# One block for the first two stages of a decoder kernel: the last group's tail moves into the first beats of the next stage

## The chip, the cores and the metric

The kernel runs on one core of a Trainium2 chip. The metric is the device time of one execution in microseconds (us); lower is better. Before and after are compared by medians of several runs, and one execution of each is taken with the hardware profiler. The core's engines are TensorE (PE in the profile, its weight loads PEld), VectorE (DVE), ScalarE (ACT), GpSimd (POOL) and SyncE (SP), which here only issues transfers. Each takes its own instructions in order and waits on counting semaphores.

## The reference

The input x has 64 sequences of 128 tokens of width 128. Three blocks follow one another, each ending in a layer norm over the width:

```python
x = _layernorm(x + _L0_attn_ref(x, ...))            # state-space block: projection, short convolution, scan over 128 steps, gate, projection
x = _layernorm(x + _L0_xattn_ref(x, ctx_1024, ...)) # slot attention over 77 context rows, 3 iterations, each with a GRU cell
x = _layernorm(x + _L0_ffn_ref(x, ...))             # 8 experts, each token goes to one
```

The tail of the first block for one group of tokens is: `y * silu(z)`, the output projection `@ W_out`, the residual, and the layer norm. The slot attention works on each sequence by itself: RMS norm of the slots, scores against the context, softmax over the slots, normalisation over the context, update, GRU. So the first sequences' slot attention needs nothing of the last sequences' state-space block.

## The kernel before

The 64 sequences form 16 groups of 4 sequences (512 tokens). Three stages run one after the other, all in fp32.

**State-space stage** (`mamba_stage`, lines 127 to 1027). It walks over the groups g = 0 to 15. Each group has 16 states; every state is scanned on VectorE, multiplied on GpSimd (`product`, line 414) and added up in PSUM by TensorE (`add_y`, line 898, which counts `y_added`). The tail of a group is spread by hand over the next group: `gated` (line 688, VectorE: y times the gate), `turn_y` and `turned` (lines 843 and 506, TensorE turns the product half by half, ScalarE copies it out), `project` (line 856, TensorE: four matmuls with `w_out`, two with `centre`, which subtracts the mean), `centred` (line 512, ScalarE: copy and square), `variance` (line 863, TensorE), `log_variance` and `root` (lines 518 and 522, ScalarE: logarithm and exponential for the root), and `normed` (line 695, VectorE, writes the group's slice of `x1T`). Group 15 has no group after it, so its tail stands by itself after the loop (lines 664 to 669, 772, 773 and 1020 to 1025). The stage also writes the projected context of each group (`kq_rows`, `vw_rows`) to DRAM. The stage is a block of its own: at its end (line 1027) all engines meet before any goes on.

**Slot stage** (`slot_stage`, line 1033). It opens a second block and reuses the same SBUF and PSUM. A unit is one iteration of one group; there are 48 units. They are run as a pipeline written out by hand: beat n of each engine's loop (lines 1418, 1526, 1726 and 1906) works on the first part of unit n (`ssq`, `mean_sq`, `root`, `scores`, `root_spread`, `maxima`, `exps`), the middle of unit n-1 (`den`, `den_spread`, `weights`) and the GRU of unit n-2 (`gate_hn`, `gate_h`, `gate_x` and so on). On TensorE the order of a beat is fixed: GRU of n-2, `den(n-1)`, `root_spread(n)`, more GRU, `den_spread(n-1)`, the rest of the GRU, `ssq(n+1)`, `scores(n+1)`. Ahead of beat 0 stand `ssq(0)`, `scores(0)`, and a small matmul with the router weights `w_r`. The four small weights `w_r`, `bih`, `bhh` and `b_r` are loaded by SP at the start of this stage (lines 1262 to 1268). VectorE begins the stage so:

```python
dve.wait_ge(w_in_place, 16 * 4)                      # L1716: all four small weights
dve.tensor_tensor(bias[:, 0:2], bih[:, 0:2], bhh[:, 0:2], ALU.add).then_inc(prep_v, 1)
...
dve.wait_ge(const2, 18)                              # L1724: all constants that GpSimd fills
for n in range(N + 1):
    if live(n):
        mean_sq(n)
```

GpSimd first fills 18 constants (lines 1312 to 1330). The first four groups' units (n = 0 to 3) read `x1T` of groups 0 to 3 only; group 15's slice is read by the last quarter of the units.

**Expert stage** (`expert_stage`, line 1946) shares the slot stage's block already; an engine enters it when it has finished its part before and the routing is known.

Of the kernel before, what the change touches and what calls it, by code (L numbers as in the profile page):

```python
# [12 lines left out]
P = 128  # L13
GB = 4
# [41 lines left out]


def build_program(nc, t, out):
    x, ctx_in = t["x"], t["ctx_1024"]
# [11 lines left out]
    with ExitStack() as stack:  # L71
# [17 lines left out]
        with ExitStack() as first_two:  # L89
            M = ctx_in.shape[1]  # L90
            x1T = first_two.enter_context(nc.sbuf_tensor("x1T", [P, NT], F32))
            whhT = first_two.enter_context(nc.sbuf_tensor("whhT", [P, 3 * P], F32))
            kq_rows = nc.dram_tensor("kq_rows", [NG, P, GB * M], F32).ap()
            vw_rows = nc.dram_tensor("vw_rows", [NG, GB * M, 3 * P], F32).ap()
            kq_stored = first_two.enter_context(nc.semaphore("kq_stored"))
            vw_stored = first_two.enter_context(nc.semaphore("vw_stored"))
            made = whhT, kq_rows, vw_rows, kq_stored, vw_stored
            with ExitStack() as stage:
                mamba_stage(nc, t, *places(nc, stage), x1T, ident, made, NG, NS, C, R)
            sem = places(nc, stack)[2]  # L100
            slot_over = sem("slot_over")
            block = nc.Block()
            blk = block.__enter__()
            with ExitStack() as stage:
                sb, psum, _ = places(nc, stage)
                slot_stage(nc, t, sb, psum, sem, blk, slot_over, x1T, ident, made, xs, pieces, tile_consts, base, base_start, e_index, NG)
        with ExitStack() as stage:
# [4 lines left out]

def mamba_stage(nc, t, sb, psum, sem, x1T, ident, made, NG, NS, C, R):

# [13 lines left out]
    SCALE = float(P) ** -0.5  # L128
    whhT, kq_rows, vw_rows, kq_stored, vw_stored = made
    w_in = sb("w_in", [P, 4 * P])  # L130
    w_conv = sb("w_conv", [P, KW, C * P])
# [6 lines left out]
    d_diag = sb("d_diag", [P, C, P])  # L138
    w_out = sb("w_out", [P, C, P])
    w_mean = sb("w_mean", [P, C])  # L140
    centre = sb("centre", [P, P])
    all_one = sb("all_one", [P, P])
    eps_col = sb("eps_col", [P, 1])

    x_tok = sb("x_tok", [P, GB, P])
    xdbl = sb("xdbl", [XW, T])
    xb = sb("xb", [P, 2, C, T])
    sz = sb("sz", [P, GB, C * P])
    relu = sb("relu", [P, C, T])
# [22 lines left out]
    kq_out = sb("kq_out", [P, GB * M])  # L172
    vw_out = sb("vw_out", [P, 3, 3 * P])
    yz = sb("yz", [P, GB, C, P])
    yzT = sb("yzT", [P, C, T])
# [104 lines left out]

    block = nc.Block()
    blk = block.__enter__()

    @blk.sync
    def _(sp):
# [168 lines left out]
    def _(act):  # L454
# [209 lines left out]
        read_unit(NG - 1, "V2")  # L664
        turned(NG - 1, 0)
        turned(NG - 1, 1)
        centred(NG - 1)
        log_variance(NG - 1)
        root(NG - 1)

    @blk.vector
    def _(dve):
# [98 lines left out]
        over_groups(group)  # L771
        gated(NG - 1)
        normed(NG - 1)

    @blk.tensor
    def _(pe):
# [244 lines left out]
        add_y(NG - 1, 1, NS - 1)  # L1021
        turn_y(NG - 1, 0)
        turn_y(NG - 1, 1)
        project(NG - 1)
        variance(NG - 1)

    block.__exit__(None, None, None)

# [3 lines left out]

def slot_stage(nc, t, sb, psum, sem, blk, slot_over, x1T, ident, made, xs, pieces, tile_consts, base, base_start, e_index, NG):

# [5 lines left out]
    m_half3, all_ones, j_index, const3 = tile_consts  # L1040
    whhT, kq_rows, vw_rows, kq_stored, vw_stored = made
    NE = t["L0_ffn_Wr"].shape[1]
    CAP = (xs.shape[0] - SPARE) // NE
# [26 lines left out]
    vw = sb("vw", [M, RING, GB, 3 * P])  # L1070
    bih = sb("bih", [P, 3])
    bhh = sb("bhh", [P, 3])
    bias = sb("bias", [P, 3])
# [26 lines left out]
    pad_rows = sb("pad_rows", [P, PER, XROW])  # L1100
    w_r = sb("w_r", [P, NE])
    w_rows = sb("w_rows", [P, P + NE])
    b_r = sb("b_r", [P, NE])
    not_after = sb("not_after", [P, P])
# [12 lines left out]
    mv2 = [sb(f"mv2_{k}", [P, GB, 2]) for k in range(FOUR)]  # L1117
    rstd2 = [sb(f"rstd2_{k}", [P, GB]) for k in range(FOUR)]
    ps_s = psum("ps_s", [P, T])
    ps_rs = psum("ps_rs", [P, T])  # L1120
    ps_d = psum("ps_d", [P, T])
    ps_r = psum("ps_r", [P, T])
    ps_z = psum("ps_z", [P, T])
    ps_hn = psum("ps_hn", [P, T])
    ps_xn = psum("ps_xn", [P, T])
    ps_u = psum("ps_u", [P, T])
    COUNT_AT = 2 * (P + NE)

    def count_bank(g):
# [11 lines left out]
    STATE = ["keep", "mix", "h"]  # L1141
    w_in_place = sem("slot_w_loaded")
    const2 = sem("const2")
# [102 lines left out]
    def _(sp):  # L1246
        sp.wait_ge(kq_stored, 16 * NG)
        sp.wait_ge(vw_stored, 32 * NG)

# [11 lines left out]
        load_ctx(0)  # L1261
        for dst, src in [
            (w_r[:], t["L0_ffn_Wr"]),
            (bih[:], t["L0_xattn_gru_bih"].rearrange("(j p) -> p j", p=P)),
            (bhh[:], t["L0_xattn_gru_bhh"].rearrange("(j p) -> p j", p=P)),
            (b_r[:], t["L0_ffn_br"].rearrange("(o e) -> o e", o=1).broadcast_to([P, NE])),
        ]:
            sp.dma_start(dst, src, allow_slow_non_contiguous=True).then_inc(w_in_place, 16)
        load_kq(1)
# [40 lines left out]
    @blk.gpsimd  # L1310
    def _(pool):
        pool.memset(ones[:], 1.0).then_inc(const2, 1)
        pool.memset(mean_one[:], 1.0 / P).then_inc(const2, 1)
        pool.memset(m_half[:], -0.5).then_inc(const2, 1)
        pool.memset(carry[:], 1.0).then_inc(const2, 1)
        pool.memset(pad_rows[:], 0.0).then_inc(const2, 1)
# [5 lines left out]
        pool.memset(not_after[:], 0.0).then_inc(const2, 1)  # L1322
        for k in range(2):
            pool.memset(ex[k][:], 1.0).then_inc(const2, 1)
            pool.memset(rse[k][:], RMS_EPS).then_inc(const2, 1)
        pool.wait_ge(const2, 15)
# [9 lines left out]
        def root_ctx(g):  # L1336
# [7 lines left out]
            pool.tensor_tensor(ctx_r[:, g % RING], ctx_r[:, g % RING], m_half[0:M], ALU.pow).then_inc(ctx_root[k], 1)  # L1344

        def root(n):
            pool.wait_ge(meaned, n + 1)
            pool.tensor_tensor(rs[n % 2][:], ms[n % 2][:], m_half[:], ALU.pow).then_inc(rooted, 1)  # L1348

# [68 lines left out]
        for n in range(N + 2):  # L1418
            if live(n):
                root(n)  # L1420
# [42 lines left out]
    def _(act):  # L1463
# [50 lines left out]
        def route_tanh(g):  # L1514
# [4 lines left out]
            act.activation(route[g % FOUR][:], lg[g % FOUR][:], ACT.Tanh, scale=0.5).then_inc(routed, 1)  # L1519

        square(0)
        sum_ctx(0, range(GB))
        act.wait_ge(prep_v, 5)
        act.wait_ge(const2, 18)

        for n in range(N + 2):
# [14 lines left out]
            if live(n + 1):  # L1541
                square(n + 1)
            if live(n):
                exps(n)
            g = post(n, 1)
            if g is not None:
# [19 lines left out]
    def _(dve):  # L1566
# [148 lines left out]

        dve.wait_ge(w_in_place, 16 * 4)  # L1716
        dve.tensor_tensor(bias[:, 0:2], bih[:, 0:2], bhh[:, 0:2], ALU.add).then_inc(prep_v, 1)
        dve.wait_ge(prep_v, 1)
        dve.tensor_scalar_mul(bias[:, 0:2], bias[:, 0:2], 0.5).then_inc(prep_v, 1)
        dve.tensor_scalar_mul(bias[:, 2:3], bhh[:, 2:3], 0.5).then_inc(prep_v, 1)  # L1720
        dve.tensor_copy(w_rows[:, 0:P], ident[:]).then_inc(prep_v, 1)
        dve.wait_ge(prep_pe, 1)
        dve.scalar_tensor_tensor(w_rows[:, P:], ps_u[:, 0:NE], -1.0 / P, w_r[:], ALU.mult, ALU.add).then_inc(prep_v, 1)
        dve.wait_ge(const2, 18)  # L1724

        for n in range(N + 1):
            if live(n):
                mean_sq(n)
            g = post(n, 2)
            if g is not None:  # L1730
# [14 lines left out]
            if live(n - 1):  # L1745
                weights(n - 1)
            g = post(n, 5)
            if g is not None:
# [12 lines left out]
            if live(n):  # L1761
                normaliser(n)
            g = end(n, 1)
            if g is not None:
# [42 lines left out]
    def _(pe):  # L1807
# [91 lines left out]
        pe.wait_ge(const2, 2)  # L1899
        ssq(0)  # L1900
        scores(0)
        pe.wait_ge(const2, 18)
        pe.wait_ge(w_in_place, 16 * 4)
        pe.matmul(ps_u[:, 0:NE], ones[:], w_r[:], start=True, stop=True).then_inc(prep_pe, 1)

        for n in range(N + 2):
# [10 lines left out]
            if live(n):  # L1917
                root_spread(n)
            if live(n - 2):
                gate_h(n - 2, 1, ps_z, z_read)  # L1920
# [347 lines left out]
```

## Time and profile before

| | |
|---|---|
| median of 3 runs | 1556.2 us (1553.29 to 1559.28) |
| profiled execution | 1554.87 us, its span 1553.0 us |
| granted TensorE clock, mean over the span | 0.956 of full |
| busy share of the span | PE 89%, DVE 78%, POOL 79%, ACT 71% |

The span runs from the first to the last instruction of the profile; 1.87 us of the execution's time lie around it. A busy PE is not PE at its peak, since matmuls are pipelined; consecutive groups of matmuls overlap a little, so the distance from one start to the next says more than the sum of durations. An instruction's line in the timeline gives start, duration, engine, line of the kernel, what it writes and reads, and in brackets how long its engine sat idle before it and who released it.

### The profile page before, as it was taken

What the parts mean: (1) busy time and instruction counts of PE and PEld (TensorE: products, weight loads), DVE (VectorE), ACT (ScalarE), POOL (GpSimd) and SP (SyncE); (2) the same over time, 40 slices, a digit from 0 to 9 for tenths busy, and PEclk for the clock granted to TensorE, in tenths of its full rate; (3) what the DMA queues carried; (4) which work ended last, traced back from release to release, by engine and by line L of the source; (5) the groups of instructions that cost most, each with busy time, mean ns of one, the idle gap of its engine ahead of it and who ended that gap; (6) DMA issues with size and microseconds to landing.
All of it is one profiled execution on the core that took longest, in us unless ns stands there. A gap on an engine that the chain in (4) does not pass through costs nothing. (4 is left out here: it accounts for less than half of the span.)

```text
span 1553.0 us, 27695 instructions
## 1 busy us (share of the span) xinstructions
PE 1385.3 (89%) x8898; PEld 1081.1 (70%) x8898; DVE 1215.6 (78%) x2143; ACT 1105.3 (71%) x2296; POOL 1223.9 (79%) x845
## 2 busy tenths in 40 slices
PE   5899999999999999999987799999999999549993
PEld 2676667667766766666665588878888777449993
DVE  1899999999999999999998177777777787735452
ACT  3888998889888988898885466666666655215552
POOL 1899999999999999999998344567777776635665
PEclk8899999999999999999999599999999999769997
DMA  4334342343334333433231344323427000047771
GB/s 137 97 103 138 123 130 94 129 125 132 115 118 131 112 123 109 145 119 122 97 123 57 113 169 151 131 66 121 145 89 298 13 8 10 23 141 195 212 210 32
DMA packets 114560, 182.75 MB, mean 118 GB/s; under 512 B 12210, under 2 KB 75637, under 8 KB 114432
## 3 DMA queue, kind: packets, MB, share of 16 engines
q1 hardware_dynamic: 109888, 172.68, 34.5%
q0 software_dynamic: 4544, 8.47, 1.6%
q8 instruction: 67, 1.10, 0.3%
q14 instruction: 61, 0.50, 0.1%
HBM read 126.37 MB, written 55.66 MB: 117 GB/s over the span
## 5 line engine op out<-in xcount | busy, mean ns | idle before, releaser
L423 POOL TENSOR_TENSOR hc<-state,c_rows 128x1024 f32<-128x1024 f32 x256 | 599.7, 2375 | 26.4 <-DVE state L721 26.3
L721 DVE TENSOR_TENSOR_SCAN state<-ps_op,inp 128x512 f32<-128x512 f32 x352 | 406.8, 1205 | 7.8 <-issue 3.3
L902 PE MATMUL ps_y<-ident,hc 128*128 128x128 f32 x2048 | 255.5, 274 | 22.2 <-POOL hc L423 21.7
L902 PEld LDWEIGHTS ps_y<-ident,hc 128*128 128x128 f32 x2048 | 228.4, 142 | 64.0 <-POOL hc L423 47.4
L550 ACT ACTIVATE ps_op<-dt,a_neg 128x512 f32<-128x512 f32 x352 | 238.4, 690 | 40.5 <-DVE state L721 36.1
L721 DVE TENSOR_TENSOR_SCAN state<-da_side,ps_op 128x512 f32<-128x512 f32 x160 | 184.0, 1199 | 16.6 <-PE ps_op L919 16.6
L704 DVE TENSOR_TENSOR inp<-dtx,ps_b 128x1024 f32<-128x1024 f32 x128 | 153.7, 1200 | 45.7 <-POOL dtx L396 25.7
L1348 POOL TENSOR_TENSOR rs<-ms,m_half 128x4 f32<-128x4 f32 x48 | 68.0, 1417 | 121.7 <-DVE ms L1569 121.5
L1486 ACT ACTIVATE ex<-sc,nmx,ctx_r 77x128 f32<-77x128 f32 x192 | 92.4, 482 | 97.9 <-DVE nmx L1582 97.9
L557 ACT ACTIVATE inpT<-dtxT,b_tok 128x256 f32<-128x256 f32 x320 | 135.8, 500 | 0.0
L408 POOL TENSOR_TENSOR inp<-dtx,b_rows 128x1024 f32<-128x1024 f32 x48 | 120.2, 2504 | 0.0
L2078 POOL DMA_INDIRECT out_x<-orow,target x78 | 77.2, 989 | 43.1 <-ACT orow L2099 22.2
L547 ACT ACTIVATE da_side<-dt,a_neg 128x512 f32<-128x512 f32 x160 | 109.7, 715 | 0.0
L919 PEld LDWEIGHTS ps_op<-ident,inpT 128*128 128x128 f32 x640 | 73.1, 142 | 47.7 <-issue 30.6
L919 PE MATMUL ps_op<-ident,inpT 128*128 128x128 f32 x640 | 96.2, 278 | 9.3 <-DVE state L721 6.4
L911 PE MATMUL ps_b<-ident,b_tok 128*128 128x128 f32 x512 | 80.9, 282 | 25.2 <-DVE inp L704 25.2
L911 PEld LDWEIGHTS ps_b<-ident,b_tok 128*128 128x128 f32 x512 | 58.6, 139 | 52.6 <-DVE inp L704 32.7
L2109 ACT ACTIVATE act_h<-ps_h 128x512 f32<-128x512 f32 x78 | 46.3, 597 | 68.5 <-PE ps_h L2219 65.1
L1416 POOL DMA_INDIRECT sorted_x<-row,dest x60 | 62.7, 1045 | 26.5 <-issue 14.5
L2228 PEld LDWEIGHTS ps_yy<-w,act_h 128*128 128x128 f32 x624 | 75.6, 192 | 2.0
L2228 PE MATMUL ps_yy<-w,act_h 128*128 128x128 f32 x624 | 75.8, 275 | 0.0
L2219 PE MATMUL ps_h<-xcol,w 128*128 128x256 f32 x312 | 74.7, 383 | 0.0
(251 smaller groups left out, 3156.8 us busy)
## 6 DMA issues: line engine op xcount, KB each, us to landing
c_rows<-bc_rows SPq DMA_DIRECT2D x128, 512.0 KB, 3.7
sorted_x<-pad_rows SPq DMA_DIRECT2D x8, 4160.0 KB
w<-in_L_ffn_W SPq DMA_DIRECT2D x78, 256.0 KB
b_rows<-bc_rows SPq DMA_DIRECT2D x48, 256.0 KB, 5.1
vw<-vw_rows SPq DMA_DIRECT2D x16, 462.0 KB
vw_rows<-vw_out SPq DMA_DIRECT2D x16, 384.0 KB
xrow<-sorted_x SPq DMA_DIRECT2D x39, 130.0 KB
x_tok<-in_x SPq DMA_DIRECT2D x16, 256.0 KB, 4.6
```

The costliest lines, as they stand in the source:

```text
L408: pool.tensor_tensor(inp[:, n % RING], dtx[:, par], over_c(b_rows[:, s]), ALU.mult).then_inc(pool_fed, 1)
L423: pool.tensor_tensor(hc[:, n % RING], state[:, n % RING], over_c(c_rows[:, slot, n % 2]), ALU.mult).then_inc(hc_ready, 1)
L547: act.activation(da_side[:, at % 2, c], dt[:, par, c], ACT.Exp, scale=a_neg[:, c, n:n + 1]).then_inc(side_da, 1)
L550: act.activation(op_bank(g, n, c)[:], dt[:, par, c], ACT.Exp, scale=a_neg[:, c, n:n + 1]).then_inc(da_ready, 1)
L557: ins = act.activation(inpT[:, at % 2, b], dtxT[:, b].rearrange("p c d -> p (c d)"), ACT.Copy, scale=b_tok[:, par, b, n:n + 1])
L704: dve.tensor_tensor(inp[:, n % RING], dtx[:, par], over_c(ps_b[:]), ALU.mult).then_inc(dve_fed, 1)
L721: dve.tensor_tensor_scan(state[:, n % RING, c], decays, inputs, 0.0, ALU.mult, ALU.add).then_inc(state_ready, 1)
L902: ins = pe.matmul(ps_y[:, b, c], hc[:, n % RING, c, b * P:(b + 1) * P], ident[:], start=False, stop=n == NS - 1, is_transpose=True, skip_g ...
L911: ins = pe.transpose(ps_b[:, b * P:(b + 1) * P], b_tok[:, par, b, n:n + 1].broadcast_to([P, P]), ident[:])
L919: ins = pe.transpose(op_bank(g, n, c)[:, b * P:(b + 1) * P], inpT[:, at % 2, b, c * P:(c + 1) * P], ident[:])
L1486: act.activation(ex[p][0:M, b * P:(b + 1) * P], sc[p][:, b * P:(b + 1) * P], ACT.Exp, bias=nmx[p][:, b:b + 1], scale=ctx_r[:, g % RING, b: ...
L2228: ins = pe.matmul(ps_yy[par][:, s * P:(s + 1) * P], act_h[:, par, c, s * P:(s + 1) * P], w2[:, buf, c], start=c == 0, stop=c == FC - 1)
```

## The change

The state-space stage no longer opens a block of its own; both stages are written into the block that was the slot stage's. The tail of group 15 is not run at the end of the first stage: its functions are handed over in an object `tail` and called from the slot stage's code. Every engine's slot part begins by waiting until the last `add_y` has been counted (`tail.loop_over`), since the SBUF is reused; the tiles that the tail needs (`w_out`, `centre`, `all_one`, `eps_col`, `sz`, `yz`, `yzT`, `cent`, `sq`) are allocated last in the first stage, and the slot stage's PSUM banks are put in another order, so that the tail's two banks are those of `ps_z` and `ps_xn`, which beat 2 is the first to use. The four small weights are loaded by SP in the first stage, right after its first `load_c`. GpSimd fills seven constants first, does `root(0)`, and then the rest; VectorE makes the bias after `mean_sq(0)`, and `w_rows` after `normaliser(0)`. Core of the diff:

```diff
 (state-space stage, SP, after the first four load_c)
+        for dst, src in [
+            (w_r[:], t["L0_ffn_Wr"]),
+            (bih[:], ...), (bhh[:], ...), (b_r[:], ...),
+        ]:
+            sp.dma_start(dst, src, allow_slow_non_contiguous=True).then_inc(w_in_place, 16)
 (ScalarE)
         read_unit(NG - 1, "V2")
-        turned(NG - 1, 0)
-        turned(NG - 1, 1)
-        centred(NG - 1)
-        log_variance(NG - 1)
-        root(NG - 1)
+        tail.turned, tail.centred, tail.log_variance, tail.root = turned, centred, log_variance, root
 (VectorE)
-        gated(NG - 1)
-        normed(NG - 1)
+        tail.gated, tail.normed = gated, normed
 (TensorE)
         add_y(NG - 1, 1, NS - 1)
-        turn_y(NG - 1, 0)
-        turn_y(NG - 1, 1)
-        project(NG - 1)
-        variance(NG - 1)
-
-    block.__exit__(None, None, None)
+        tail.turn_y, tail.project, tail.variance = turn_y, project, variance
+
+    tail.loop_over = y_added, NS * NG
 (slot stage, PSUM)
+    ps_z = psum("ps_z", [P, T])
+    ps_xn = psum("ps_xn", [P, T])
+    ps_r = psum("ps_r", [P, T])
     ps_s, ps_rs, ps_d
-    ps_r, ps_z
     ps_hn
-    ps_xn
     ps_u
 (SP)
-        sp.wait_ge(kq_stored, 16 * NG)
-        sp.wait_ge(vw_stored, 32 * NG)
+        sp.wait_ge(*tail.loop_over)
+        sp.wait_ge(kq_stored, 16 * LAST)
+        sp.wait_ge(vw_stored, 32 * LAST)
         load_kq(0)
         load_ctx(0)
-        (the four small weights)
 ...
+            if g == LAST:
+                sp.wait_ge(kq_stored, 16 * NG)
+                sp.wait_ge(vw_stored, 32 * NG)
 (GpSimd)
+        pool.wait_ge(*tail.loop_over)
         pool.memset(ones[:], 1.0).then_inc(const2, 1)
         pool.memset(mean_one[:], 1.0 / P).then_inc(const2, 1)
         pool.memset(m_half[:], -0.5).then_inc(const2, 1)
+        (ex and rse, moved here: four memsets)
+        pool.wait_ge(const2, 7)
+        root(0)
         pool.memset(carry[:], 1.0).then_inc(const2, 1)
 ...
-            if live(n):
+            if live(n) and n > 0:
                 root(n)
 (ScalarE)
+        act.wait_ge(*tail.loop_over)
         square(0)
+        tail.turned(LAST, 0)
+        tail.turned(LAST, 1)
         sum_ctx(0, range(GB))
-        act.wait_ge(prep_v, 5)
-        act.wait_ge(const2, 18)
+        act.wait_ge(prep_v, 3)
+        act.wait_ge(const2, 7)
 ...
             if live(n + 1):
                 square(n + 1)
+            if n == 1:
+                tail.log_variance(LAST)
+                tail.root(LAST)
             if live(n):
                 exps(n)
+            if n == 0:
+                tail.centred(LAST)
 (VectorE)
-        (wait for the four weights, bias, w_rows, wait for const2 18)
+        tail.gated(LAST)
         for n in range(N + 1):
             if live(n):
                 mean_sq(n)
+            if n == 0:
+                (wait for the four weights, bias: four instructions)
 ...
             if live(n - 1):
                 weights(n - 1)
+            if n == 1:
+                tail.normed(LAST)
 ...
             if live(n):
                 normaliser(n)
+            if n == 0:
+                (w_rows: wait for prep_pe, one instruction, wait for const2 18)
 (TensorE)
         pe.wait_ge(const2, 2)
         ssq(0)
+        tail.turn_y(LAST, 0)
+        tail.turn_y(LAST, 1)
         scores(0)
-        pe.wait_ge(const2, 18)
         pe.wait_ge(w_in_place, 16 * 4)
         pe.matmul(ps_u[:, 0:NE], ones[:], w_r[:], start=True, stop=True).then_inc(prep_pe, 1)
 ...
                 root_spread(n)
+            if n == 0:
+                tail.project(LAST)
+                pe.wait_ge(const2, 18)
+            if n == 1:
+                tail.variance(LAST)
             if live(n - 2):
                 gate_h(n - 2, 1, ps_z, z_read)
```

## Rows read from the trace of the kernel before

**Rows 1.** Windows: length, busy PE, PEld, DVE, ACT, POOL (instructions), clock, DMA share, GB/s.

```profile
852.00:866.79 14.79, 8.84 (x16) 3.57 (x16) 1.92 (x2) 3.57 (x6) 0.00 (x0) 0.63 0.00 0
866.79:867.07 0.28, 0.00 (x0) 0.00 (x0) 0.00 (x0) 0.00 (x0) 0.00 (x0) 0.50 0.00 0
867.07:887.45 20.38, 15.69 (x71) 14.81 (x72) 5.48 (x20) 9.19 (x38) 8.19 (x27) 0.50 0.58 157
...
906.00:1250.00 344.00, 339.39 (x2409) 279.96 (x2408) 262.06 (x751) 223.72 (x632) 232.90 (x251) 1.00 0.33 120
```

**Rows 2.** Timeline of group 15's tail, at the end of the first block.

```profile
850.90 1.10 PE L902 MATMUL ps_y<-ident,hc 128*128 128x128 f32 x8 [1.66 <-POOL hc L423]
...
853.31 1.11 PE L853 MATMUL ps_misc<-ident,yz 128*128 128x128 f32 x4 [1.32 <-DVE yz L692]
...
855.10 1.12 PE L853 MATMUL ps_misc<-ident,yz 128*128 128x128 f32 x4 [0.68 <-ACT yzT L510]
...
856.89 3.78 PE L860 MATMUL ps_misc<-yzT,w_out 128*128 128x512 f32 x4 [0.67 <-ACT yzT L510]
...
860.46 1.91 PE L861 MATMUL ps_misc<-x1T,centre 128*128 128x512 f32 x2
...
863.55 1.13 PE L867 MATMUL ps_misc<-sq,all_one 128*128 128x512 f32 x2 [1.17 <-ACT sq L516]
...
866.10 0.69 DVE L697 TENSOR_TENSOR x1T<-cent,sq 128x512 f32<-128x512 f32 x1 [12.84 <-ACT sq L524]
```

**Rows 3.** Timeline from the second block's start to the first GRU matmul.

```profile
867.09 0.63 ACT L1475 ACTIVATE sq<-x1T 128x512 f32<-128x512 f32 x1 [1.02 <-PEq L1027]
...
867.86 1.84 PE L1847 MATMUL ps_r<-mean_one,sq 128*128 128x1 f32 x8 [3.19 <-ACT sq L1475]
...
869.89 1.99 PE L1856 MATMUL ps_s<-x1T,kq 128*77 128x128 f32 x8 [0.19 <-DMA kq<-kq_rows]
...
873.08 0.16 DVE L1717 TENSOR_TENSOR bias<-bih,bhh 128x2 f32<-128x2 f32 x1 [6.30 <-DMA b_r<-in_L_ffn_br]
...
875.22 1.14 PE L1864 MATMUL ps_rs<-ident,rs 128*77 128x128 f32 x4 [1.46 <-POOL rs L1348]
...
876.15 1.71 PE L1847 MATMUL ps_r<-mean_one,sq 128*128 128x1 f32 x8
...
877.72 1.97 PE L1856 MATMUL ps_s<-x1T,kq 128*77 128x128 f32 x8
...
880.63 1.86 PE L1872 MATMUL ps_d<-rse,ex 78*128 78x1 f32 x8 [0.94 <-DVE rse L1588]
...
885.68 1.97 PE L1856 MATMUL ps_s<-x1T,kq 128*77 128x128 f32 x8
...
887.45 1.91 PE L1883 MATMUL ps_hn<-x1T,whhT 128*128 128x512 f32 x2
```

**Rows 4.** Half-microsecond windows in which the granted clock changed; columns as in rows 1.

```profile
852.00:852.50 0.50, 0.00 (x0) 0.00 (x0) 0.47 (x1) 0.00 (x0) 0.00 (x0) 0.87 0.00 0
...
862.50:863.00 0.50, 0.00 (x0) 0.00 (x0) 0.00 (x0) 0.50 (x2) 0.00 (x0) 0.89 0.00 0
...
866.00:866.50 0.50, 0.00 (x0) 0.00 (x0) 0.41 (x1) 0.06 (x1) 0.00 (x0) 0.53 0.00 0
...
889.50:890.00 0.50, 0.50 (x2) 0.03 (x1) 0.00 (x0) 0.50 (x1) 0.50 (x1) 0.58 0.32 93
```

**Rows 5.** Timeline of the next beat's same instructions, at full clock.

```profile
895.66 0.95 PE L1847 MATMUL ps_r<-mean_one,sq 128*128 128x1 f32 x8
896.48 1.08 PE L1856 MATMUL ps_s<-x1T,kq 128*77 128x128 f32 x8
897.39 1.02 PE L1883 MATMUL ps_hn<-x1T,whhT 128*128 128x512 f32 x2
```

**Rows 6.** Timeline of SP's queue around the place of the early loads.

```profile
27.21 3.55 SPq L344 DMA_DIRECT2D c_rows<-bc_rows  x4
...
43.15 0.38 SPq L357 DMA_DIRECT2D x_tok<-in_x  x1
```

More of the change, by code:

```diff
@@ L55, in places @@
     return sb, psum, sem
+class Tail:
+    pass
 def build_program(nc, t, out):
@@ L97, in build_program @@
             made = whhT, kq_rows, vw_rows, kq_stored, vw_stored
-            with ExitStack() as stage:
-                mamba_stage(nc, t, *places(nc, stage), x1T, ident, made, NG, NS, C, R)
+            w_r = first_two.enter_context(nc.sbuf_tensor("w_r", [P, NE], F32))
+            bih = first_two.enter_context(nc.sbuf_tensor("bih", [P, 3], F32))
+            bhh = first_two.enter_context(nc.sbuf_tensor("bhh", [P, 3], F32))
+            b_r = first_two.enter_context(nc.sbuf_tensor("b_r", [P, NE], F32))
             sem = places(nc, stack)[2]
+            w_in_place = sem("slot_w_loaded")
+            slot_in = w_r, bih, bhh, b_r, w_in_place
             slot_over = sem("slot_over")
@@ L103, in build_program @@
             blk = block.__enter__()
+            tail = Tail()
             with ExitStack() as stage:
                 sb, psum, _ = places(nc, stage)
-                slot_stage(nc, t, sb, psum, sem, blk, slot_over, x1T, ident, made, xs, pieces, tile_consts, base, base_start, e_index, NG)
+                mamba_stage(nc, t, sb, psum, sem, blk, tail, slot_in, x1T, ident, made, NG, NS, C, R)
+            with ExitStack() as stage:
+                sb, psum, _ = places(nc, stage)
+                slot_stage(nc, t, sb, psum, sem, blk, tail, slot_in, slot_over, x1T, ident, made, xs, pieces, tile_consts, base, base_start, e_index, NG)
         with ExitStack() as stage:
@@ L110, in build_program, with mamba_stage @@
             block.__exit__(None, None, None)
-def mamba_stage(nc, t, sb, psum, sem, x1T, ident, made, NG, NS, C, R):
+def mamba_stage(nc, t, sb, psum, sem, blk, tail, slot_in, x1T, ident, made, NG, NS, C, R):
     KW = t["L0_attn_conv_w"].shape[1]
@@ L129, in mamba_stage @@
     whhT, kq_rows, vw_rows, kq_stored, vw_stored = made
+    w_r, bih, bhh, b_r, w_in_place = slot_in
     w_in = sb("w_in", [P, 4 * P])
@@ L138, in mamba_stage @@
     d_diag = sb("d_diag", [P, C, P])
-    w_out = sb("w_out", [P, C, P])
     w_mean = sb("w_mean", [P, C])
-    centre = sb("centre", [P, P])
-    all_one = sb("all_one", [P, P])
-    eps_col = sb("eps_col", [P, 1])
     x_tok = sb("x_tok", [P, GB, P])
@@ L147, in mamba_stage @@
     xb = sb("xb", [P, 2, C, T])
-    sz = sb("sz", [P, GB, C * P])
     relu = sb("relu", [P, C, T])
@@ L173, in mamba_stage @@
     vw_out = sb("vw_out", [P, 3, 3 * P])
+    w_out = sb("w_out", [P, C, P])
+    centre = sb("centre", [P, P])
+    all_one = sb("all_one", [P, P])
+    eps_col = sb("eps_col", [P, 1])
+    sz = sb("sz", [P, GB, C * P])
     yz = sb("yz", [P, GB, C, P])
@@ L279, in x_slot @@
         return x1T[:, bass.ds(g * T, T)]
-    block = nc.Block()
-    blk = block.__enter__()
     @blk.sync
@@ L352, in _ @@
             load_c(0, 0, pair)
+        for dst, src in [
+            (w_r[:], t["L0_ffn_Wr"]),
+            (bih[:], t["L0_xattn_gru_bih"].rearrange("(j p) -> p j", p=P)),
+            (bhh[:], t["L0_xattn_gru_bhh"].rearrange("(j p) -> p j", p=P)),
+            (b_r[:], t["L0_ffn_br"].rearrange("(o e) -> o e", o=1).broadcast_to([P, w_r.shape[1]])),
+        ]:
+            sp.dma_start(dst, src, allow_slow_non_contiguous=True).then_inc(w_in_place, 16)
         def group(g, par, first, last):
@@ L1021, in _, with slot_stage @@
         add_y(NG - 1, 1, NS - 1)
-        turn_y(NG - 1, 0)
-        turn_y(NG - 1, 1)
-        project(NG - 1)
-        variance(NG - 1)
-    block.__exit__(None, None, None)
+        tail.turn_y, tail.project, tail.variance = turn_y, project, variance
+    tail.loop_over = y_added, NS * NG
 ITERS = 3
-def slot_stage(nc, t, sb, psum, sem, blk, slot_over, x1T, ident, made, xs, pieces, tile_consts, base, base_start, e_index, NG):
+def slot_stage(nc, t, sb, psum, sem, blk, tail, slot_in, slot_over, x1T, ident, made, xs, pieces, tile_consts, base, base_start, e_index, NG):
     M = t["ctx_1024"].shape[1]
@@ L1041, in slot_stage @@
     whhT, kq_rows, vw_rows, kq_stored, vw_stored = made
+    w_r, bih, bhh, b_r, w_in_place = slot_in
     NE = t["L0_ffn_Wr"].shape[1]
@@ L1070, in slot_stage @@
     vw = sb("vw", [M, RING, GB, 3 * P])
-    bih = sb("bih", [P, 3])
-    bhh = sb("bhh", [P, 3])
     bias = sb("bias", [P, 3])
@@ L1100, in slot_stage @@
     pad_rows = sb("pad_rows", [P, PER, XROW])
-    w_r = sb("w_r", [P, NE])
     w_rows = sb("w_rows", [P, P + NE])
-    b_r = sb("b_r", [P, NE])
     not_after = sb("not_after", [P, P])
@@ L1121, in slot_stage @@
     ps_d = psum("ps_d", [P, T])
-    ps_r = psum("ps_r", [P, T])
-    ps_z = psum("ps_z", [P, T])
     ps_hn = psum("ps_hn", [P, T])
-    ps_xn = psum("ps_xn", [P, T])
     ps_u = psum("ps_u", [P, T])
     COUNT_AT = 2 * (P + NE)
+    LAST = NG - 1
     def count_bank(g):
@@ L1141, in slot_stage @@
     STATE = ["keep", "mix", "h"]
-    w_in_place = sem("slot_w_loaded")
     const2 = sem("const2")
@@ L1261, in _ @@
         load_ctx(0)
[L1262 to L1268, printed above, removed]
         load_kq(1)
@@ L1314, in _, with root @@
         pool.memset(m_half[:], -0.5).then_inc(const2, 1)
+        for k in range(2):
+            pool.memset(ex[k][:], 1.0).then_inc(const2, 1)
+            pool.memset(rse[k][:], RMS_EPS).then_inc(const2, 1)
+        def root(n):
+            pool.wait_ge(meaned, n + 1)
+            pool.tensor_tensor(rs[n % 2][:], ms[n % 2][:], m_half[:], ALU.pow).then_inc(rooted, 1)
+        pool.wait_ge(const2, 7)
+        root(0)
         pool.memset(carry[:], 1.0).then_inc(const2, 1)
@@ L1322, in _ @@
         pool.memset(not_after[:], 0.0).then_inc(const2, 1)
-        for k in range(2):
-            pool.memset(ex[k][:], 1.0).then_inc(const2, 1)
-            pool.memset(rse[k][:], RMS_EPS).then_inc(const2, 1)
         pool.wait_ge(const2, 15)
@@ L1344, in root_ctx @@
             pool.tensor_tensor(ctx_r[:, g % RING], ctx_r[:, g % RING], m_half[0:M], ALU.pow).then_inc(ctx_root[k], 1)
-        def root(n):
-            pool.wait_ge(meaned, n + 1)
-            pool.tensor_tensor(rs[n % 2][:], ms[n % 2][:], m_half[:], ALU.pow).then_inc(rooted, 1)
         def halve(n):
@@ L1714, in destinations @@
                 dve.sem_inc(slot_over, 1)
[L1716 to L1724, printed above, removed]
+        tail.gated(LAST)
         for n in range(N + 1):
@@ L1728, in _ @@
                 mean_sq(n)
+            if n == 0:
+                dve.wait_ge(w_in_place, 16 * 4)
+                dve.tensor_tensor(bias[:, 0:2], bih[:, 0:2], bhh[:, 0:2], ALU.add).then_inc(prep_v, 1)
+                dve.wait_ge(prep_v, 1)
+                dve.tensor_scalar_mul(bias[:, 0:2], bias[:, 0:2], 0.5).then_inc(prep_v, 1)
+                dve.tensor_scalar_mul(bias[:, 2:3], bhh[:, 2:3], 0.5).then_inc(prep_v, 1)
+                dve.tensor_copy(w_rows[:, 0:P], ident[:]).then_inc(prep_v, 1)
             g = post(n, 2)
@@ L1762, in _ @@
                 normaliser(n)
+            if n == 0:
+                dve.wait_ge(prep_pe, 1)
+                dve.scalar_tensor_tensor(w_rows[:, P:], ps_u[:, 0:NE], -1.0 / P, w_r[:], ALU.mult, ALU.add).then_inc(prep_v, 1)
+                dve.wait_ge(const2, 18)
             g = end(n, 1)
```

## Prediction

> **What bounds the kernel now.** Start with the windows, because they split the span into stages with different limits. Through most of the slot stage, from 906 to 1250 us, TensorE is busy for 339.39 of 344.00 us at full clock, and no other engine reaches 80% [rows 1]. There TensorE sets the pace, beat after beat, so whatever lets the first GRU matmul of unit 0 (`gate_hn(0)`) start earlier moves the rest of the slot stage, and the expert stage behind it, forward by as much. In front of this lies a stretch of two windows in which nothing is near its limit. From 852.00 to 866.79 us group 15's tail runs alone: TensorE is busy for 8.84 of 14.79 us, VectorE for 1.92, GpSimd for nothing. From 867.07 to 887.45 the slot pipeline fills: TensorE 15.69 of 20.38 us, at half clock throughout [rows 1]. The meeting of the engines itself is the window of 0.28 us between them, so the boundary is cheap; what costs is that two thin chains stand one after the other.
>
> Then the timeline, to see what each chain waits for. The tail is strictly serial: the last `add_y` ends at 852.00, the two `turn_y` start at 853.31 and 855.10, `project` at 856.89, `variance` at 863.55, and `normed` ends at 866.79, TensorE waiting each time for VectorE or ScalarE [rows 2]. In the slot stage `square(0)` starts at 867.09, `ssq(0)` at 867.86, `scores(0)` at 869.89. Then VectorE waits until 873.08 for the last of the four small weights [rows 3], and `mean_sq(0)`, on which `root(0)` and `root_spread(0)` depend, stands behind that wait. `root_spread(0)` starts at 875.22, `ssq(1)` at 876.15, `scores(1)` at 877.72, `den(0)` at 880.63 after 0.94 us of waiting, `gate_hn(0)` at 887.45 [rows 3].
>
> **The sum: when does `gate_hn(0)` start?** After the change both chains start at 852.00, when the last `add_y` has ended, and share TensorE. I lay TensorE's instructions one behind the other in their new order. As price I take distances from start to start wherever the stretch was dense, all at half clock, since the clock fell at that place too [rows 4].
>
> - `square(0)` can start at 852.05, and `ssq(0)` follows 0.77 later, as from 867.09 to 867.86 [rows 3]: 852.82. GpSimd's `ones` and `mean_one` come first in its list and are there by then.
> - `ssq` takes 1.57 (876.15 to 877.72) [rows 3], so `turn_y(0)` starts at 854.39. Its input `yz` is ready by about 853.3, as before [rows 2].
> - To the second `turn_y`, with ScalarE's copy between, 1.79 (853.31 to 855.10) [rows 2]: 856.18. That `turn_y` is four transposes like `root_spread`, 0.93 (875.22 to 876.15) [rows 3]: 857.11.
> - `scores(0)` takes 1.77 (885.68 to 887.45) [rows 3]: 858.88. Its `kq` arrived 2.8 us after the stage's start (869.89 against 867.07) [rows 1, 3], so it is in place at 854.8 now and hidden.
> - The small matmul with `w_r`: two matmuls of 8 columns, bounded by 0 and the 0.93 of four transposes; I take 0.5: 859.4. The weights it waits for have been there for 800 us.
> - `root_spread(0)` 0.93: 860.3. `project`: four matmuls from 856.89 to 860.46 make 3.57, six make 5.36 [rows 2]: 865.7.
> - `ssq(1)` and `scores(1)`, 1.57 and 1.77: 869.0.
> - `den(0)` to `gate_hn(0)`, 880.63 to 887.45, is 6.82 [rows 3], and `variance` now stands in it with two matmuls of 512 columns at half clock, a third of `project`, 1.79 [rows 2]: **877.6**.
>
> So at half clock `gate_hn(0)` starts 887.45 - 877.6 = 9.85 us earlier.
>
> Does TensorE really not wait in this chain? `den(0)` needs the reciprocals, which released it 5.41 us after `root_spread(0)` before (875.22 to 880.63) [rows 3]; that gives 864.8 now, 4.2 us before TensorE comes to it. This slack is the cover for the moved bias and `w_rows` instructions on VectorE, some six of them of 0.16 us like the one shown [rows 3], for `root_ctx(0)` on GpSimd, and for `turned` on ScalarE. `log_variance` and `root` now stand in front of `exps(1)` on ScalarE. From the end of `variance` (864.68) to `normed` (866.10) they took 1.42 us before [rows 2], so `exps(1)` begins about 1.5 us behind `variance`, near 875, and ends near 877; behind it on VectorE wait `normaliser(1)` and `mean_sq(2)`, and TensorE's next GRU matmul (`gate_h`) needs that at about 879.5. The cover is about 2 us; without it each us late would cost one. `centred` on ScalarE stands behind `exps(0)` and before `sum_ctx(1)`; `variance` needs it at 871.6, and it can start when `project` ends, 6 us ahead. `normed` is needed by no unit for hundreds of us.
>
> The early loads cost nothing I can see: SP's queue is empty from 30.76 to 43.15 [rows 6], and the four took at most the 6.0 us from the slot stage's start to 873.08 [rows 1, 3]. Without that cover they would delay the next `x_tok`. The waits of SP for the last `add_y` have nothing urgent behind them. The spared boundary (0.28 us) and the spared wait for the weights are already in the chain's new start.
>
> **The clock.** This is the term that the trace does not settle. The granted clock fell in the half microsecond from 852.0, rose in that from 862.5, fell again in that from 866.0 and rose only in that from 889.5 [rows 4], half is 1.2 and full 2.4 GHz. It rose 5.6 us after `project` began, whose matmuls of 512 columns follow one another without a gap [rows 2], and again 2 us after `gate_hn(0)`, a matmul of the same form [rows 3]. Between 867.07 and 887.45 TensorE was busy for 15.69 of 20.38 us and stayed at half [rows 1]: transposes and the narrow `ssq` and `den` did not raise it. In the new order `project` begins at 860.3; 5.6 us later is 865.9, just as `ssq(1)` begins. If the clock then holds as long as it did before (3.4 us), `ssq(1)` and `scores(1)` take 0.82 and 0.91 (895.66 to 896.48 to 897.39) [rows 5] in place of 1.57 and 1.77. That saves 1.6 us; the bounds are 0, and half of what is left to `gate_hn(0)`, 5.9 us. I take 1.6, because the stretch between is again mostly of the narrow kind.
>
> The Trainium skill, page "TensorE: Matmul & The Clock Gate", section "Part 4: PE-mode transpose", says that transposes do not count as work for the clock gate in the way other matmuls do. The trace agrees, with 20 us at half clock on a mostly busy engine [rows 1]. Taken strictly, the rule says that weaving transposes around `project` buys no clock: the sum would then stand at 9.85 us, and with the row's rise after `project` it stands at 11.45.
>
> Sum: 9.85 + 1.6 = 11.45 us off the profiled execution's 1554.87 us (span 1553.0 and 1.87 around it): 1543.4. The median of the runs shown is 1556.2, 1.3 above that execution, so the forecast is **1544.7 us**. About 0.5% (7.8 us, to 1548.4) is what a measurement of this kernel tells from no change.
>
> **Rivals.**
>
> - *No help from the clock.* It rises too late in `project`, or falls at once: 9.85 us, 1546.3. For it speaks the rise only at the very end of `project` before [rows 2, 4]; against it that `ssq(1)` follows without a gap. Chance 0.20.
> - *The clock stays up.* TensorE hardly pauses from 857 on, so it could hold to `gate_hn(0)`: up to 5.9 us more than at half, 1540.5. Against it speak the 20 us at half [rows 1]. Chance 0.05.
> - *The gain is hidden or halved.* Either ScalarE and VectorE, with the tail's instructions between the beats, set beats 0 and 1 (a late `exps(1)` eats the 2 us cover and 4 more), which gives about 1550; or the end hangs on something that does not move with `gate_hn(0)`, such as the 4 MB page clears that the scatters wait for, which gives 1556. Against the second speaks a DMA share of 0.33 between 906 and 1250 with TensorE without pauses [rows 1]. Chance 0.13 together.
> - *Slower.* The clock's rise in beat 2 hangs on dense wide matmuls; if the new order shifts it past them, whole beats run at half. A beat is 9.9 us from 887.45 to 897.39 [rows 3, 5], the first 2 of them at half clock, so about 8.9 at full, and each such beat costs 8.9. At 1.3 beats it eats the gain; from 2.2 on the kernel is slower by over 0.5%; three beats would give 1571. Against it: the same GRU matmuls come in the same order and raised the clock within 2 us before [rows 3, 4]. Chance 0.04.
>
> **Numbers.** The forecast has 0.58. Faster by over 0.5% come nearly all of it (0.55), the clock that stays up (0.05) and four fifths of the case without the clock (0.16): 0.76. Slower is 0.04, and the rest, 0.20, lies within 0.5%. The range runs from the clock that stays up, with 1 us for the spread of the runs (the runs before lie within 3 us of their median), 1539.5, to the halved gain, 1550.5. Outside it are the gain that is hidden altogether, the slow case and the tails: under 0.2.
>
> **What would show it.** Right: in the new trace `gate_hn(0)` starts about 25.6 us after the last `add_y` ends (35.45 before) at half clock, 24 with the clock's help; VectorE waits for no weight; `project` runs right behind `root_spread(0)`, without a gap to `ssq(1)`; from `gate_hn(0)` to the last instruction the time is as before within 2 us. Wrong: TensorE idle for over 2 us in front of `den(0)`, `den_spread(0)` or the first `gate_h`; a beat behind `gate_hn(0)` longer than before; the four loads in front of something needed at 25 to 45 us.

## The result and the profile after

The kernel after takes 1536.65 us (median of 4 runs, 1535.36 to 1538.45) against 1557.03 before (now 4 runs, 1553.29 to 1559.28): ratio 0.9877, 95% interval 0.9863 to 0.9891. Its profiled execution takes 1535.57 us, its span is 1533.7. The forecast was 1544.7, the range ended at 1539.5: the sign was right, the size too small by 8 us.

Stage windows of the profile after, columns as in [rows 1]; the first reaches from the end of the last `add_y` to the start of `gate_hn(0)`:

```profile
850.39:867.61 17.22, 15.35 (x87) 12.74 (x87) 6.25 (x20) 11.16 (x38) 8.13 (x27) 0.80 0.69 169
...
900.00:1250.00 350.00, 345.74 (x2463) 286.04 (x2462) 267.57 (x772) 228.59 (x647) 239.55 (x259) 1.00 0.32 114
```

What took 14.79 + 0.28 + 20.38 us [rows 1] takes 17.22, with TensorE busy for 15.35 of them at a mean clock of 0.80. I call this stretch D: 35.45 before, 17.22 after. The slot stage behind it is limited by TensorE as it was (busy for 345.74 of 350.00 us from 900 on). TensorE's timeline of the stretch:

```profile
851.21 1.84 PE L1866 MATMUL ps_r<-mean_one,sq 128*128 128x1 f32 x8 [0.81 <-POOL rse L1321]
...
852.91 1.09 PE L865 MATMUL ps_misc<-ident,yz 128*128 128x128 f32 x4
...
854.68 1.12 PE L865 MATMUL ps_misc<-ident,yz 128*128 128x128 f32 x4 [0.68 <-ACT yzT L527]
...
855.58 1.91 PE L1875 MATMUL ps_s<-x1T,kq 128*77 128x128 f32 x8
...
857.58 0.81 PE L1883 MATMUL ps_rs<-ident,rs 128*77 128x128 f32 x4
...
858.22 1.88 PE L872 MATMUL ps_misc<-yzT,w_out 128*128 128x512 f32 x4
...
860.80 0.95 PE L1866 MATMUL ps_r<-mean_one,sq 128*128 128x1 f32 x8
...
862.66 1.05 PE L1891 MATMUL ps_d<-rse,ex 78*128 78x1 f32 x8
...
864.59 1.02 PE L879 MATMUL ps_misc<-sq,all_one 128*128 128x512 f32 x2
...
866.70 1.08 PE L1875 MATMUL ps_s<-x1T,kq 128*77 128x128 f32 x8
...
867.61 1.02 PE L1902 MATMUL ps_hn<-x1T,whhT 128*128 128x512 f32 x2
```

The order is the one laid out in the prediction, and up to `root_spread(0)` the times are too: `scores(0)` 5.19 us behind the last `add_y` (forecast 5.11), `root_spread(0)` 7.19 (7.4). From there the rows shown take about half of what was forecast: `project`'s four matmuls 1.88 us against 3.78 [rows 2], `ssq(1)` 0.95 against 1.71 [rows 3]. The half-microsecond windows say why (the column before the last two is the granted clock):

```profile
851.00:851.50 0.50, 0.29 (x2) 0.33 (x2) 0.50 (x1) 0.06 (x1) 0.50 (x3) 0.61 0.15 25
857.00:857.50 0.50, 0.50 (x5) 0.50 (x3) 0.00 (x0) 0.50 (x5) 0.00 (x0) 0.50 0.73 158
857.50:858.00 0.50, 0.50 (x4) 0.50 (x4) 0.00 (x0) 0.47 (x2) 0.21 (x1) 0.56 0.75 175
858.00:858.50 0.50, 0.50 (x5) 0.42 (x4) 0.01 (x1) 0.50 (x2) 0.32 (x2) 1.00 0.74 149
```

The clock fell in the half microsecond from 851.0, behind the last `add_y` as before [rows 4], but rose again at about 857.9 (worked out from the mean of its half microsecond). That is ahead of `project`, while `root_spread(0)` ran, behind the second `turn_y`, `scores(0)` and the `w_r` matmul in one piece. It then stayed at full (2.4 GHz) into the slot stage. Before, it came back for good in the half microsecond from 889.5 [rows 4], though TensorE had been busy without a pause since `den(0)`:

```profile
880.63:889.50 8.87, 8.87 (x35) 7.81 (x36) 3.41 (x13) 5.66 (x27) 3.75 (x5) 0.50 0.36 110
```

The spans differ by 19.3 us. From the last `add_y` to the second `gate_hn` they differ by 18.37 (45.39 to 27.02); the 46 later beats are 0.73 longer after, what follows them is within 0.1, and the scan loop within 0.2. The remaining 1.45 lie ahead of the first scan (39.28 before, 37.83 after). I put the start and the later beats down to the spread of executions, not to the change: in three executions of the kernel after, the repeats below included, the first scan begins at 37.83, 40.15 and 39.53, and the 46 beats take 432.69, 435.41 and 431.96 (431.96 before).

### The profile page after: what moved, and what is told of

It reads as the page before. It is cut to its first block and busy times, and to the rows that moved or that the text cites. A ratio compares the mean times of both kernels' runs of the same rounds, so it can differ in the third digit from the quotient of the medians.

```text
span 1533.7 us, 27686 instructions
## 1 busy us (share of the span) xinstructions
PE 1375.4 (90%) x8898; PEld 1075.9 (70%) x8898; DVE 1215.4 (79%) x2143; ACT 1105.4 (72%) x2296; POOL 1222.6 (80%) x845
```

## Experiments

**The tail in one piece.** One block and early weights as after, but nothing woven:

```diff
+        tail.turn_y(LAST, 0); tail.turn_y(LAST, 1); tail.project(LAST); tail.variance(LAST)
         pe.wait_ge(const2, 2)
         ssq(0)
-        tail.turn_y(LAST, 0); tail.turn_y(LAST, 1)
 (and so on ScalarE ahead of square(0), on VectorE behind gated)
```

> The kernel after, with the tail of group 15 run in one piece in front of the slot stage's first instruction on each engine (one block and early weights kept). D is the time from the end of the last add_y to the start of gate_hn(0): 35.45 us before, 17.22 after. Theory 'weaving fills TensorE, and the granted clock follows': the two chains stand one behind the other again, only the boundary (0.28) and the wait for the small weights (about 3.5) are gone, the clock is half in the stretch again: D about 31.5, time 4 us below the kernel before (ratio 0.997). Rival 'one block and early weights are most of it': D at most 24, ratio 0.992 or less.

Measured: ratio 0.9974 (0.9962 to 0.9987), 1553.96 us, D 31.35.

```profile
852.99:867.50 14.51, 8.84 (x17) 3.57 (x16) 1.59 (x2) 3.97 (x7) 1.27 (x7) 0.63 0.50 132
867.50:884.34 16.84, 15.38 (x71) 14.65 (x72) 5.71 (x21) 8.57 (x38) 6.85 (x20) 0.50 0.24 75
```

TensorE's 15.38 us of work in the second window are those of before (15.69), at half clock all along. So the one block, the early weights and the new order of the constants and the bias are worth 4.1 us of D, and weaving, with the clock that follows it, the other 14.1. The first theory's D (31.5) fits to 0.2 us.

**Early weights alone**, in the kernel before (the four loads moved in SP's list, the tiles allocated for both stages):

> The kernel before, two blocks, with the four small weights loaded in the first stage as in the kernel after. VectorE then waits in the slot stage for the 18 constants (ready at 870.5) and no longer for the weights (873.08). Both theories: mean_sq(0) about 3.2 us earlier, D about 32.3, ratio 0.998. If the removed wait alone lets the clock rise earlier in the fill: D about 27, ratio 0.9945.

Measured: ratio 0.9983 (0.9974 to 0.9993), 1555.79 us, D 34.01. The clock did not come earlier:

```profile
853.39:867.50 14.11, 8.84 (x16) 3.58 (x16) 1.24 (x2) 3.57 (x6) 0.00 (x0) 0.63 0.00 0
867.50:887.40 19.90, 15.34 (x70) 14.81 (x71) 7.05 (x21) 9.18 (x38) 8.17 (x27) 0.50 0.57 160
```

D fell by 1.4 and not by 3.2: `root_spread(0)` starts 21.79 us behind the last `add_y` instead of 23.22. VectorE no longer waits for the weights, but for the next thing in its list: `w_rows`, ahead of `mean_sq(0)`, needs the `w_r` matmul, which stands behind `scores(0)` on TensorE:

```profile
873.28 0.44 PE L1904 MATMUL ps_u<-w_r,ones 128*128 128x8 f32 x2
...
873.75 0.17 DVE L1723 SCALAR_TENSOR_TENSOR w_rows<-ps_u,w_r 128x8 f32<-128x8 f32 x1 [3.81 <-PE ps_u L1904]
```

The constants, which the forecast named, were ready 1.8 us before that.

**Late weights**, in the kernel after (the loads back behind the first `kq` and `ctx`):

> The kernel after with the four small weights loaded again where the kernel before loads them, behind the first kq and ctx in the slot stage. They land about 6 us after the last add_y, against 3.2 us at which the woven order first asks for them on VectorE (bias, ahead of maxima(0)) and about 7 us on TensorE (the w_r matmul). Theory 'the weave hides the loads': D within 1 us of 17.22, same time as after. Rival 'the early loads are worth the 3 to 4 us of the wait that they removed': D 20 to 21, 3 us slower than after.

Measured: ratio 0.9882 (0.9866 to 0.9899), 1537.70 us, D 17.18, the same as after. VectorE's wait is there, and nothing waits behind it; the second row is `maxima(0)`, released by `root_spread(0)` as after:

```profile
857.60 0.16 DVE L1737 TENSOR_TENSOR bias<-bih,bhh 128x2 f32<-128x2 f32 x1 [2.46 <-DMA b_r<-in_L_ffn_br]
...
860.35 0.68 DVE L1591 TENSOR_TENSOR sc<-sc,ps_rs 77x512 f32<-77x512 f32 x1 [2.16 <-PE ps_rs L1883]
```

The early loads were worth something only in the old order (1.4 us of D); in the woven one the move of the bias behind `mean_sq(0)` already hides them.

**Wide matmuls in the pauses of the kernel before:**

```diff
+        def wide():
+            pe.matmul(ps_z[:], whhT[:, 0:P], x1T[:, 0:T], start=True, stop=True)
+        wide()
         ssq(0)
         scores(0)
+        wide()
...
```

> The kernel before with five added matmuls of 512 columns whose results nobody reads, put where TensorE stands waiting: one behind variance of group 15, one ahead of ssq(0), one behind scores(0), one behind the w_r matmul, one behind scores(1). Theory 'the clock is the missing term': the clock is full for most of the fill; from root_spread(0) to gate_hn(0) 12.23 us become 6.5 to 8, D about 30, ratio 0.996 to 0.997. Rival 'the chains of waits and not the clock': D unchanged or up to 2 us longer, ratio 1.000 to 1.001.

Measured: ratio 0.9997 (0.9983 to 1.0011), 1557.62 us, D 34.74. The windows are cut where the clock changed:

```profile
866.00:870.50 4.50, 2.77 (x13) 1.40 (x11) 0.69 (x1) 1.95 (x3) 1.97 (x12) 1.00 0.20 51
870.50:877.50 7.00, 5.88 (x16) 3.68 (x17) 0.76 (x6) 2.39 (x10) 2.92 (x13) 0.52 0.69 171
877.50:884.00 6.50, 4.50 (x33) 3.59 (x32) 2.11 (x7) 3.97 (x18) 2.27 (x3) 0.99 0.67 167
884.00:888.08 4.08, 4.08 (x25) 4.08 (x24) 2.61 (x7) 1.96 (x8) 1.03 (x1) 0.56 0.53 158
```

```profile
877.24 0.81 PE L1866 MATMUL ps_rs<-ident,rs 128*77 128x128 f32 x4
...
882.31 1.05 PE L1874 MATMUL ps_d<-rse,ex 78*128 78x1 f32 x8 [1.68 <-DVE rse L1590]
```

The clock was full for 11 of the last 22 us, and D fell by 0.7. This is a net figure: the added matmuls run in front of `root_spread(0)`, which starts 23.90 us behind the last `add_y` instead of 23.22, so that 1.39 us were gained behind it and 0.68 lost before. From `root_spread(0)` to `den(0)` it is 5.07 us (5.41 before [rows 3]): TensorE waits there for `maxima`, `exps` and the reciprocals, which take VectorE and ScalarE 3.93 us from the first line of `maxima(0)` to the reciprocal, as in the kernel before. From about 884.5 on, behind `den(0)`, the clock is at half again. The rival's numbers came nearer. In the old order a clock raised in this way is not the missing term; what a full clock all through the old fill would give was not run.

**Narrow or wide matmuls in the place of `project`.** In the kernel after, the tail's end is left out and its place on TensorE filled (the profile shows each call of a matmul, here and in `project`, as two instructions):

```diff
             if n == 0:
-                tail.project(LAST)
+                narrow(3)      # 12 matmuls of 1 column; in the sister kernel wide(3): 3 of 512
                 pe.wait_ge(const2, 18)
             if n == 1:
-                tail.variance(LAST)
+                narrow(1)      # wide(1)
```

> The kernel after without project, centred, variance, log_variance, root and normed of group 15 (their work is left out, so group 15 goes on with its raw input); in their places TensorE runs 12 and 4 matmuls of one column each with full 128x128 weights, which fill about the same time on it. Theory 'a TensorE without pauses holds the clock, whatever the matmuls': the clock rises at the same place as after, near 7.5 us behind the last add_y, and stays full, D 16.5 to 17.5. Rival 'the wide matmuls of project and variance hold it': the clock falls back to half within 4 us of its rise or does not rise, D 20 to 24.5.

> As e_narrow (project, centred, variance, log_variance, root and normed of group 15 left out, so group 15 goes on with its raw input), but with three matmuls of 512 columns that nobody reads in the place of project and one in that of variance, in place of the twelve and four of one column. Theory 'the wide matmuls hold the clock': it rises near 7 us behind the last add_y and is full through most of the stretch to gate_hn(0), D 16.5 to 18.5, the time that of after and 5 to 9 us under e_narrow. Rival 'it was the missing tail work or chance in e_narrow': the clock falls back near 10.5 us, D 20 to 22.

Measured: narrow 1545.50 us (ratio 0.9925, 0.9905 to 0.9945), D 21.71; wide 1537.70 (0.9873, 0.9849 to 0.9897), D 17.28. Narrow, in windows from the rise of the clock on:

```profile
859.00:861.50 2.50, 2.50 (x25) 2.50 (x24) 1.52 (x3) 0.87 (x4) 0.89 (x1) 1.00 0.76 164
861.50:862.00 0.50, 0.50 (x6) 0.50 (x6) 0.00 (x0) 0.50 (x4) 0.00 (x0) 0.93 0.83 169
862.00:872.74 10.74, 10.74 (x54) 10.74 (x54) 3.71 (x15) 6.47 (x31) 3.32 (x5) 0.50 0.41 109
```

Wide:

```profile
858.50:861.50 3.00, 3.00 (x13) 1.56 (x11) 1.52 (x3) 1.24 (x4) 1.00 (x1) 1.00 0.78 142
861.50:867.96 6.46, 6.08 (x49) 5.27 (x48) 3.09 (x12) 4.28 (x19) 2.28 (x3) 1.00 0.77 169
```

TensorE is busy without a pause in the narrow kernel and, but for 0.38 us, in the wide one. The clock rises near the same place in both (7.5 and 7.7 us behind the last `add_y`); with one-column matmuls it falls 3.4 us later and stays at half past `gate_hn(0)`, with 512-column ones it stays at full. The two differ by 4.4 us of D, and all four runs of the narrow kernel are slower than all four of the wide one. My theory that a TensorE without pauses holds the clock, whatever the matmuls, is refuted. Whether the wide ones hold it or the narrow ones let it fall, the pair alone does not say.

**Nothing in their place** (`project` and the rest left out):

> The kernel after without project, centred, variance, log_variance, root and normed of group 15 (left out, group 15 goes on with its raw input), and nothing in their place. TensorE has a pause of some 2.6 us ahead of den(0). Theory 'a TensorE without pauses holds the clock': it falls, D 17.5 to 19. Rival 'narrow matmuls with a pause keep it as well': D about 16.3, the chain to den(0) being 12.3 from the last add_y.

Measured, one run: 1538.83 us, D 18.21.

```profile
857.50:864.50 7.00, 4.31 (x35) 3.79 (x34) 2.19 (x8) 5.46 (x22) 2.56 (x5) 0.99 0.74 176
859.80:862.50 2.70, 1.11 (x10) 0.88 (x9) 0.43 (x3) 2.19 (x10) 0.00 (x0) 1.00 0.79 183
864.50:868.68 4.18, 4.18 (x22) 4.18 (x21) 2.61 (x7) 1.98 (x9) 1.01 (x1) 0.50 0.53 160
```

The clock holds for 7 us, over the pause in front of `den(0)`, and falls 14 us behind the last `add_y`; with the narrow matmuls and no pause it held for 3.4. So the clock got to 14 us without any matmul in these places, and it was the narrow fillers, not the lack of `project`, with which it fell before that. D fits the first theory's 17.5 to 19, but that the pause made the clock fall is not shown: in two executions of the kernel after it falls at the same distance without that pause (below).

**Wide matmuls at the end of the first stage**, in the kernel after (one ahead of the last `add_y`, one behind it, into a bank that is free):

> The kernel after with two added matmuls of 512 columns that nobody reads, one in TensorE's pause ahead of the last add_y, one in its pause behind it. Theory 'wide matmuls keep the clock up': no fall at the end of the first stage; ssq(0) to root_spread(0) run at full clock, 7.2 us become about 5, D about 15, 2 us faster than after. Rival 'the fall hangs on the pauses or on the time alone': the clock falls there all the same, D 17 to 18.

Measured: ratio 0.9881 (0.9865 to 0.9898), 1537.49 us, D 16.46: no gain over after that can be told.

```profile
851.54:856.06 4.52, 3.84 (x30) 2.86 (x28) 1.81 (x6) 2.03 (x6) 3.61 (x14) 1.00 0.61 163
856.06:862.50 6.44, 5.77 (x37) 4.11 (x35) 2.00 (x7) 5.05 (x21) 2.71 (x12) 1.00 0.83 182
862.50:865.50 3.00, 2.69 (x8) 1.73 (x9) 1.18 (x3) 2.04 (x10) 1.82 (x3) 0.50 0.78 171
```

The clock does not fall at the end of the loop, and `root_spread(0)` starts after 4.52 us instead of 7.19. But `den(0)` starts at 10.13 and waits for the reciprocals again (0.67 us), and the clock falls at 11.0 and is half until about 14.4, so that `variance` runs at half. Of 2.7 us gained, 0.8 are left at `gate_hn(0)`. Neither forecast fits: the clock did stay up at the end of the loop, but D did not come down to 15.

**After, unchanged, twice more:**

> The kernel after once more, unchanged, for a second profile. If the early rise of the clock is a matter of the work, it rises again 7 to 8 us after the last add_y and D is 17 to 18; if it was luck of that one execution, D is 20 to 26.

> The kernel after once more, unchanged, for a third profile. D between 17.2 (clock full from 7 us on) and 18.7 (with a dip between 13.7 and 17.2 us, as in the profile before this one); the clock rises near 7 us behind the last add_y in any case.

Measured, one run each: 1541.63 us with D 18.71, and 1537.57 with D 18.76. The first forecast had ended at 18. Of the 4.06 us between the two runs, 3.45 lie in the later slot beats. Windows of the first of the two, and its `variance`:

```profile
852.81:860.00 7.19, 5.70 (x28) 5.33 (x27) 1.81 (x6) 2.97 (x11) 4.57 (x22) 0.53 0.71 180
860.00:866.50 6.50, 6.12 (x36) 4.40 (x37) 2.18 (x8) 5.00 (x20) 2.30 (x3) 1.00 0.76 169
866.50:870.00 3.50, 3.50 (x14) 2.39 (x13) 1.88 (x5) 2.44 (x6) 1.27 (x2) 0.54 0.54 154
...
866.84 1.92 PE L879 MATMUL ps_misc<-sq,all_one 128*128 128x512 f32 x2
```

The rise a little over 7 us behind the last `add_y` is there in all three profiles of this kernel. In two of the three the clock is at half from about 14.0 to 17.4 us; it falls while `root_spread(1)` runs, ahead of `variance`. That costs 1.5 us of D, of which 0.7 are left at the second `gate_hn` (27.72 against 27.02), since the first `gate_h` then waits for nothing. By D the gain of the change is thus 16.7 to 18.2 us, by the second `gate_hn` 17.7 to 18.4; the interval of the ratio makes it 17.0 to 21.3.

## Why the prediction missed

**Right: where the time lies and in which order it goes.** TensorE without waits sets the time between the last `add_y` and `gate_hn(0)`, and `gate_hn(0)` moves the end. In the fill only 0.68, 0.4 and (at the start) 0.81 us of waits are left on TensorE. The second to the tenth slot beat take 8.71 or 8.72 us each in both kernels, and from `gate_hn(0)` to the last instruction it is 666.1 us (665.6 before), so an earlier `gate_hn(0)` does pass to the end. The half-clock prices fitted as far as the clock was at half: `project` was forecast at 8.3 and starts at 7.83. In the narrow kernel, at half clock from `den(0)` to `gate_hn(0)`, that stretch takes 8.28 us with one-column matmuls in the place of `variance` (forecast with `variance` 8.61).

**Right: the covers, but for one.** The early loads, the bias and `w_rows` cost nothing that shows. The cover of 2 us for `exps(1)` behind `log_variance` was worked out at half clock; at full clock TensorE comes sooner, and its first `gate_h` waits 0.82 us for `mean_sq(2)`, the wait that the prediction named. Timeline of TensorE after, right behind the stretch:

```profile
869.45 1.12 PE L1906 MATMUL ps_r<-x1T,whhT 128*128 128x512 f32 x2 [0.82 <-DVE ms L1584]
```

**Wrong: the term of the clock.** The step reads: `project` begins at 860.3; 5.6 us later is 865.9, just as `ssq(1)` begins; I take 1.6. The place of the rise was carried over from `project`'s old surroundings, where two turns stood alone before it. In the new order the rise came ahead of `project`, so that `project` itself ran at full clock. The profiles of the experiments bear this out: by the half-microsecond windows the clock rose 7.2 to 7.7 us behind the last `add_y` in all seven woven profiles in which it had fallen, and 10.6 to 10.7 in the four that are not woven. Worked out from the starts, against the sum at half clock (25.6):

| stretch | forecast at half | measured after |
|---|---|---|
| last `add_y` to `project` | 8.3 | 7.83 |
| `project` to `ssq(1)` | 5.36 | 2.58 |
| `ssq(1)`, `scores(1)` | 3.34 | 1.86 |
| `den(0)` to `gate_hn(0)`, with `variance` | 8.61 | 4.95 |

The difference is 8.4 us (6.9 in the two repeats), 7.9 of it behind the start of `project`, where the clock was full. The clock was put at 1.6. That all of it is the clock's is an estimate from these prices: no run holds the woven order at half clock throughout. The upper bound of 5.9 was wrong as well: it began behind `project`, as if the rise could come no earlier. The rival "the clock stays up" was what happened, with a chance of 0.05 and a size (1540.5) that left `project` out. A gain of 18.2 us in D would make 1554.87 - 18.2 = 1536.7 from the profiled execution of before. That this meets the median after is in part luck: the two profiled executions differ by 19.3 us and the medians by 20.4.

**The rule on transposes.** The Trainium skill, page "TensorE: Matmul & The Clock Gate", section "Part 4: PE-mode transpose", would have left the sum at 9.85 us. The runs do not bear this out as a forecast, and they do not test the rule either. In the kernel after, the clock rose while the four transposes of `root_spread(0)` ran, with `scores(0)` and the `w_r` matmul right ahead of them, and stayed full through `root_spread(1)`; in the two repeats it fell while `root_spread(1)` ran. The prediction took the 20 us at half [rows 1] for agreement, but of the 71 matmul instructions in that window only 12 are transposes, 3.3 of 15.69 us.

**Open.** What exactly made the clock rise a little over 7 us behind the last `add_y` in every woven variant where it had fallen, and why the dip at 14 comes in two of three executions of one and the same kernel, was not separated further. That `project` and `variance` hold the clock is not shown: one-column matmuls in their places saw it fall at 10.9 us, three and one of 512 columns did not, but with nothing there it held to 14.0, as in the two repeats with both in place.

## What to carry to other kernels

When two thin chains are woven into one, price the new stretch at both levels of TensorE's clock, and let the bound of the clock term begin with the woven stretch, not where a matmul stood when the clock last rose. Look at the waits before paying for a higher clock: 11 us at full clock in the old order, with its waits, bought 0.7 us net of the matmuls that raised it; the woven order had hardly any waits, and there the clock gave some 7 to 8 (estimate from the table). And what fills a place on TensorE can matter beyond the time that it takes there: in the places of `project` and `variance`, one-column and 512-column matmuls differed by 4.4 us of D.

## What was not expected of the hardware

A TensorE that the profile shows busy without a pause (10.74 of 10.74 us) stayed at half clock on the one-column matmuls and the small ones beside them, and the clock had fallen to it 3.4 us after its rise; with matmuls of 512 columns in the same places it stayed at full. In the kernel before, TensorE was busy for 8.87 of 8.87 us at half. The Trainium skill, page "TensorE: Matmul & The Clock Gate", section "Part 1: The HAM clock gate", says that the clock follows how busy TensorE has been; if busy is read as the busy time that a profile shows, neither of these rows agrees with it.
